# Segment sums of a graph network on one core: the gate's sums kept in PSUM by block, and TensorE's register loads of the attention sums joined sixteen at a time

## The chip, the cores and the metric

The kernel is one program on 1 core of one Trainium2 chip. The metric is the device time of an execution in microseconds (us); the kernel before takes 6610.93 us, the median of 3 runs (6610.65 to 6613.12).

## The reference, cut to what matters

Eight layers run one after the other on 3125 nodes of 256 values: four graph layers and four feed-forward layers. Three of the graph layers are attention layers (4, 1 and 8 heads), and the gate of one feed-forward layer is a small attention network over a second graph of 65536 edges. All four end in the same kind of sum over the edges that arrive at a node:

```python
mx = jax.ops.segment_max(logits, dst, num_segments=n_nodes)
ex = jnp.exp(logits - mx[dst])
denom = jax.ops.segment_sum(ex, dst, num_segments=n_nodes)
out = jax.ops.segment_sum((ex / denom[dst])[:, :, None] * xl[src], dst, num_segments=n_nodes)
...
# the gate, with four heads of four values
denom = jax.ops.segment_sum(ee, dst, num_segments=M)
agg = jax.ops.segment_sum(h[src] * alpha[:, :, None], dst, num_segments=M)
```

## The kernel before, in words

The edges of a graph are sorted by destination and cut into tiles of 128: T = 440 tiles in the first graph (`k.T`), 536 in the second (`k.T2`). They are laid out so that all edges of a tile go to one block of 128 nodes; there are NB = 25 blocks. The sum over a tile's edges is a matrix product on TensorE: a one-hot matrix (edge by node within the block) is the weights, the rows of the edges are what streams through.

**Attention sums** (`seg_mean`, line 1692) run three times: H = 4 and H = 1 in the first layer (one after 830 us, one after 1790 us), H = 8 in the seventh (after 5686 us). The tiles go in 110 groups of S = 4. For each group SyncE brings the rows back from DRAM (line 1750), VectorE weighs them (`weigh`, lines 1843, 1847 and 1849; for H = 1 the weight is in the one-hot instead), and the four one-hots are made, some by GpSimd and some by VectorE (`mark`, lines 1831 and 1834). How many GpSimd makes is `by_pool(i)`: 2 for H = 1, and 3 and 2 in turn otherwise. TensorE adds each tile straight into the PSUM bank of its block, `b % 8` (fp32; two matmul records per tile; line 172 is the helper that issues them). ScalarE empties a bank when the block's last tile is in (lines 1860, 1862).

Which bank a tile goes to is data, so TensorE's sequencer reads it into registers. `Offsets` (line 187) loads eight values in one call whenever t reaches a multiple of 8 (line 198). TensorE uses two such lists: `bank`, of int32, and `room`, of uint16, the semaphore value at which the bank is free. Both loads stand behind the waits of the group:

```python
pe.wait_ge(marked_p.sem, marked_p.at(i + 1))
...
for t in range(S * i, S * i + S):
    place, room_made = bank_of(t), room_for(t)
    pe.wait_ge(emptied.sem, room_made)
```

ScalarE loads `ends` (uint16, 25 values as 8, 8, 8 and 1) in the same way. `lists()` (line 1752) makes all three lists on VectorE at the start.

**The gate's sums** (`gate_sums`, line 3283) do the same for 24 values per edge of the second graph. The values are split into three bf16 parts (a cast on ScalarE, a difference on VectorE, a cast, a difference; eight chunks of Q = 67 tiles). TensorE runs three matmuls of 24 columns per tile into a place of the tile's own in PSUM; ScalarE copies eight tiles at a time back to `gs` (line 3338); VectorE then runs a scan over the tiles of each column (line 3370), in which `k.same` says whether a tile continues the block of the one before, and copies the last tile of each block to `acc` (line 3396, register offsets from `k.nend`). One-hots for eight tiles at a time are made on VectorE (line 429). Ahead of the first matmul stand the weighing of all tiles (line 3376) and the copies of L and M into `gs` (lines 3328 and 3329). While this goes on, GpSimd scatters pair counts for the next layer (line 183).

`finish_second` (line 2959) makes the second graph's lists `k.n12`, `k.same` and `k.nend`, before the third layer's sums. Every stage ends in `fence`, which all engines but GpSimd must reach.

Of the kernel before, what the change touches and what calls it, by code (L numbers as in the profile page):

```python
# [20 lines left out]
NB = 25  # L21
# [165 lines left out]
class Offsets:  # L187
# [6 lines left out]
    def __call__(self, t):  # L194
        if self.at != t // 8:
            self.at = t // 8
            n = min(8, self.offs.shape[1] - 8 * self.at)
            _, self.regs = self.k.nc.values_load_multi_w_load_instructions(
                self.offs[0:1, 8 * self.at:8 * self.at + n], engines=[self.engine], min_val=self.least, max_val=self.top,
                skip_runtime_bounds_check_because="a tile's block is at most 24 by construction")  # L200
        return self.regs[t % 8]

# [1489 lines left out]
def seg_mean(k, T, dl, ex, out, H, kept, W=D, least=1.0e-30, M=None, own=None, x=None):  # L1692
# [11 lines left out]
    with ExitStack() as es:  # L1704
# [8 lines left out]
        bank, room, ends = sb("bank", [1, T], I32), sb("room", [1, T], U16), sb("ends", [1, NB], U16)  # L1713
# [10 lines left out]
        bank_of = Offsets(k, PE_ENGINE, bank, 7 * 512)  # L1724
        room_for = Offsets(k, PE_ENGINE, room, emptied_all + 18, emptied_all)
# [9 lines left out]
        def by_pool(i):  # L1735
            return 2 if H == 1 else 3 - i % 2
# [15 lines left out]
        def lists():  # L1752


            vec.tensor_scalar(bank[:, :], k.blocks, 7, 9, ALU.bitwise_and,
                              ALU.logical_shift_left).then_inc(listed.sem, listed.up())
            vec.tensor_scalar(room[:, :], k.blocks, float(emptied_all - 7), float(emptied_all), ALU.add,
                              ALU.max).then_inc(listed.sem, listed.up())
            vec.tensor_scalar(ends[:, 0:NB - 1], k.first.st[0:1, 1:NB], float(summed_none), None,
                              ALU.add).then_inc(listed.sem, listed.up())  # L1760
            vec.memset(ends[:, NB - 1:NB], summed_none + T).then_inc(listed.sem, listed.up())
# [110 lines left out]
        def tensor():  # L1872
            n = (0 if mv is None else 1) + (2 if H > 1 else 0)
            if H == 1 or counts:
                pe.wait_ge(ones_set.sem, ones_set.at(1))
            pe.wait_ge(listed.sem, listed.at(4))
            pe.drain().then_inc(tile_summed.sem, tile_summed.up())
            for i in range(G):
                pe.wait_ge(marked_p.sem, marked_p.at(i + 1))
                pe.wait_ge(marked.sem, marked.at(i + 1))  # L1880
                pe.wait_ge(weighed.sem, weighed.at(n * (i + 1)))
                reloaded_rows(pe, i)
                for t in range(S * i, S * i + S):
                    place, room_made = bank_of(t), room_for(t)
                    pe.wait_ge(emptied.sem, room_made)
                    mm(k, k.sums[:, bass.ds(place, V1)], oh[:, t % (RO * S), :], g[:, rows_at(t), 0:V1].rearrange(
                        "p a c -> p (a c)"), start=False, stop=False).then_inc(tile_summed.sem, tile_summed.up())
# [1059 lines left out]
def second_lists(k):  # L2947
# [7 lines left out]
    k.same = sb("same", [128, T])  # L2955
    k.nend = sb("nend", [1, NB], I32)


def finish_second(k):
    nc = k.nc  # L2960
    vec = nc.vector
    e = k.second
    T = e.T
    with ExitStack() as e2:
        blk = k.alloc(e2)("blk", [128, T])
        tile_blocks(k, T, e.st, blk, ((12, k.n12[0:1, :]),))
        k.begin()
        vec.memset(k.same[:, 0:1], 0.0)
        vec.tensor_tensor(k.same[:, 1:T], blk[:, 1:T], blk[:, 0:T - 1], ALU.is_equal)
        vec.tensor_scalar(k.nend[:, :], e.st[0:1, 1:NB + 1], 24.0, -24.0, ALU.mult, ALU.add)  # L2970
        fence(k)
# [311 lines left out]
def gate_sums(k, T, gs, L, M, acc):  # L3283
# [5 lines left out]
    Lv = L.rearrange("p (h t) -> p h t", h=4)[:, :, 0:T]  # L3289
    Lt = L.rearrange("p (h t) -> p t h", h=4)[:, 0:T, :]  # L3290
    Mv = M.rearrange("p (h t) -> p h t", h=4)[:, :, 0:T]
    Q = T // 8
    with ExitStack() as es:
        sb = k.alloc(es)
        k.begin()
        oh = sb("oh", [128, 3, 128, 8], BF)
# [5 lines left out]
        summed, kept = k.sem("gate_tile_summed"), k.sem("gate_tiles_kept")  # L3302
        joined, scanned = k.sem("tops_joined"), k.sem("column_scanned")
        off = Offsets(k, DVE_ENGINE, k.nend, 24 * (T - 1))
        gf = gs[:, :, :].rearrange("p t c -> p (t c)")

        def tensor():
            for t in range(T):
                bk, q = (t // 8) % 8, t // Q
# [4 lines left out]
                if t % 8 == 0 and t >= 64:  # L3314
                    pe.wait_ge(kept.sem, kept.at(t // 8 - 7))
                for j in range(3):
                    ins = mm(k, k.ps[bk][:, 24 * (t % 8):24 * (t % 8) + 24], oh[:, (t // 8) % 3, :, t % 8],
                             parts[:, q % 2, t % Q, j, :], start=(j == 0), stop=(j == 2))
                ins.then_inc(summed.sem, summed.up())

        def values(q):
            return gs[:, Q * q:Q * (q + 1), :]

        def part(q, j):
            return parts[:, q % 2, :, j, :]

        def scalar():
            act.copy(gs[:, :, 16:20].rearrange("p t h -> p h t"), Lv).then_inc(joined.sem, joined.up())
            act.copy(gs[:, :, 20:24].rearrange("p t h -> p h t"), Mv).then_inc(joined.sem, joined.up())
            act.wait_ge(weighed.sem, weighed.at(1))  # L3330
            act.wait_ge(joined.sem, joined.at(2))
            cast_first(0)
            cast_second(0)
            for i in range(T + 8):
                t = i - 8
                if t >= 0 and t % 8 == 7:
                    act.wait_ge(summed.sem, summed.at(t + 1))
                    act.copy(gs[:, t - 7:t + 1, :].rearrange("p t c -> p (t c)"),
                             k.ps[(t // 8) % 8][:, 0:192]).then_inc(kept.sem, kept.up())
                if i < T and i % Q == 24 and i // Q < 7:  # L3340
                    cast_first(i // Q + 1)
                if i < T and i % Q == 40 and i // Q < 7:
                    cast_second(i // Q + 1)

        def cast_first(q):
            if q >= 2:
                act.wait_ge(summed.sem, summed.at(Q * (q - 1)))
            act.copy(part(q, 0), values(q)).then_inc(cast.sem, cast.up())

        def cast_second(q):  # L3350
            act.wait_ge(rests.sem, rests.at(q + 1))
            act.copy(part(q, 1), rest[:, q % 2, :, :]).then_inc(cast.sem, cast.up())
# [11 lines left out]
        def scan(r, c0, n):  # L3364
            first, last = 128 * r, T if r == 3 else 128 * (r + 1)
            vec.wait_ge(kept.sem, kept.at(last // 8))
            if r > 0:
                vec.wait_ge(scanned.sem, scanned.at(24 * r))
            for c in range(c0, c0 + n):
                vec.tensor_tensor_scan(gs[:, first:last, c], k.same[:, first:last], gs[:, first:last, c],  # L3370
                                       0.0 if r == 0 else gs[:, first - 1, c:c + 1], ALU.mult,
                                       ALU.add).then_inc(scanned.sem, scanned.up())

        def vector():
            g4 = gs[:, :, 0:16].rearrange("p t (h c) -> p t h c", h=4)
            vec.tensor_tensor(g4, g4, bc(Lt.unsqueeze(3), [128, T, 4, 4]), ALU.mult).then_inc(weighed.sem, weighed.up())
            vec.tensor_copy(dlb[:, :], k.dl2[:, :]).then_inc(rounded.sem, rounded.up())
            vec.wait_ge(rounded.sem, rounded.at(1))
            for q in range(3):
                onehots8(k, oh[:, q, :, :], dlb, 8 * q).then_inc(marked.sem, marked.up())  # L3380
            split_first(0)
            split_second(0)
            for i in range(T):
                if i < T and i % Q == 28 and i // Q < 7:
                    split_first(i // Q + 1)
                if i < T and i % Q == 48 and i // Q < 7:
                    split_second(i // Q + 1)
                if 24 <= i < T and i % 8 == 0:
                    vec.wait_ge(summed.sem, summed.at(i - 16))
                    onehots8(k, oh[:, (i // 8) % 3, :, :], dlb, i).then_inc(marked.sem, marked.up())  # L3390
                if i % 8 == 4 and i >= 160 and i % 128 >= 32 and i % 128 < 80:
                    scan(i // 128 - 1, 4 * (i % 128 // 8 - 4), 4)
            scan(3, 0, 24)
            vec.wait_ge(scanned.sem, scanned.at(96))
            for b in range(NB):
                step(k, vec.tensor_copy(acc[:, 24 * b:24 * (b + 1)], gf[:, bass.ds(off(b), 24)]))
# [1410 lines left out]
```

## Time and profile before

| | |
|---|---|
| median of 3 runs | 6610.93 us |
| the profiled execution's own time | 6617.07 us |
| its span, first to last instruction | 6615.8 us |
| mean granted TensorE clock | 0.821 of full speed |
| busy: TensorE matmul / weight load / VectorE / ScalarE / GpSimd | 72% / 52% / 55% / 18% / 65% |
| the three attention sums (window lengths) | 265, 222 and 265 us |
| the gate's sums, 3906.7 to 4070.4 us | 164 us |

The busy shares are means over many stages with different limits, so they say nothing about these four stretches. Read those by windows of their own. A register load is not counted as busy time; it shows as a `TENSOR_LOAD` of the engine's sequencer (PEldq, ACTq, DVEq).

### The profile page before, as it was taken

How to read it: one execution, taken by the hardware profiler on the slowest of the kernel's cores; microseconds unless marked ns; L12 is line 12 of the kernel's file. 1: busy time of each engine (PE TensorE's matmuls, PEld its weight loads, DVE VectorE, ACT ScalarE, POOL GpSimd, SP SyncE). 2: the span in 40 equal slices, each digit the busy share in tenths (PEclk: the TensorE clock that was granted, in tenths of full speed). 3: DMA queues.
4: the chain of work that ended last, by engine and by line, in shares of the span. 5: the costliest groups of instructions: out<-in, count | busy, mean ns of one | idle time of the engine just before them, and what ended most of it. 6: DMA issues, size and time to landing. Idle time of an engine off the chain costs nothing. (4 is left out here: it accounts for less than half of the span.)

```text
span 6615.8 us, 74353 instructions
## 1 busy us (share of the span) xinstructions
PE 4764.8 (72%) x22237; PEld 3458.7 (52%) x22237; DVE 3615.3 (55%) x7758; ACT 1170.7 (18%) x2867; POOL 4280.8 (65%) x4994
## 2 busy tenths in 40 slices
PE   2677576867696796555777743899966998574997
PEld 2555454655574544444544433788833444363665
DVE  8787777787636457855111158310246665765223
ACT  5222111222105210000111121100022323101110
POOL 0577596577686786776777776678754776690221
PEclk9889898988898797786888855999986555795998
DMA  7577564667681143332433332344444777463102
GB/s 302 167 231 233 177 214 137 201 224 233 203 259 48 33 152 88 100 106 73 115 103 104 93 26 81 120 139 148 143 102 147 234 240 232 149 216 129 32 31 79
DMA packets 475480, 966.76 MB, mean 146 GB/s; under 512 B 105248, under 2 KB 314349, under 8 KB 465254
## 3 DMA queue, kind: packets, MB, share of 16 engines
q1 hardware_dynamic: 336406, 666.89, 29.9%
q0 software_dynamic: 138704, 295.09, 16.9%
q8 instruction: 212, 3.47, 0.2%
q14 instruction: 158, 1.29, 0.1%
HBM read 666.85 MB, written 294.24 MB: 145 GB/s over the span
## 5 line engine op out<-in xcount | busy, mean ns | idle before, releaser
L172 PE MATMUL ps<-g,oh 128*128 128x265 f32 (+3 forms) x3520 | 937.6, 425 | 407.1 <-issue 310.9
L176 POOL DMA_INDIRECT g<-xl_g,src_m x880 | 856.8, 974 | 399.6 <-issue 253.4
L172 PEld LDWEIGHTS ps<-g,oh 128*128 128x128 f32 x3520 | 726.8, 212 | 615.2 <-issue 430.4
L172 PE MATMUL ps<-g,ident 128*128 128x256 f32 x1760 | 501.5, 435 | 274.3 <-DMA g<-xl_g,src_m 274.2
L176 POOL DMA_INDIRECT wide<-gat_rows,src_n x536 | 509.1, 950 | 163.5 <-issue 162.8
L172 PE MATMUL ps<-w,hT 128*128 (+2 forms) x1808 | 487.6, 417 | 175.3 <-ACT hT L3171 175.3
L1834 POOL TENSOR_SCALAR oh<-iof,dl_m 128x128 f32<-128x128 f32 x550 | 524.7, 972 | 136.0 <-ACTq L130 77.3
L176 POOL DMA_INDIRECT gk<-h,src_m x440 | 432.2, 982 | 198.0 <-issue 131.7
L172 PEld LDWEIGHTS ps<-g,ident 128*128 128x128 f32 x1760 | 358.6, 214 | 365.6 <-DMA g<-xl_g,src_m 315.1
L176 POOL DMA_INDIRECT g<-hx_rel,xtyp x440 | 439.2, 998 | 152.1 <-issue 133.8
L183 POOL DMA_INDIRECT pair_counts<-pair_count,pair_spot x416 | 451.6, 1086 | 124.1 <-POOL pair_spot L2042 119.4
L176 POOL DMA_INDIRECT attr<-attr_rows,attr_spot x440 | 432.9, 984 | 128.5 <-POOL attr_spot L1036 120.1
L172 PEld LDWEIGHTS ps<-w,hT 128*128 128x128 f32 (+1 forms) x1808 | 354.8, 205 | 294.7 <-ACT hT L3171 221.4
L1928 DVE TENSOR_SCALAR ohT<-rowb,pidx 128x512 bf16<-128x512 bf16 x464 | 167.8, 366 | 585.3 <-PE ps L172 560.2
L2198 DVE TENSOR_TENSOR ps<-r,ps 128x512 f32<-128x512 f32 x440 | 283.6, 690 | 199.9 <-ACT r L2142 199.0
L2142 ACT ACTIVATE r<-ps 128x512 f32<-128x512 f32 x440 | 238.9, 595 | 866.2 <-PE ps L172 858.3
L172 PE MATMUL ps<-xr,ohT 128*128 x2640 | 356.2, 288 | 23.0 <-issue 9.3
L172 PE MATMUL ps<-h,ohT 128*128 x1320 | 361.9, 413 | 13.0 <-issue 13.0
L176 POOL DMA_INDIRECT xt<-two_rows,node x56 | 54.2, 968 | 460.1 <-PE ps L4576 325.3
L172 PEld LDWEIGHTS ps<-xr,ohT 128*128 128x128 bf16 x2640 | 274.8, 104 | 109.4 <-issue 40.3
L1664 DVE TENSOR_TENSOR h<-h,ps 128x256 f32 x440 | 185.3, 421 | 188.3 <-PE ps L172 129.3
L2166 DVE TENSOR_TENSOR r<-ps,attb 128x512 f32<-128x512 f32 x440 | 281.0, 680 | 0.1
(643 smaller groups left out, 8864.4 us busy)
## 6 DMA issues: line engine op xcount, KB each, us to landing
kept_g<-g SPq DMA_DIRECT2D x220, 512.0 KB, 3.2
g<-kept_g SPq DMA_DIRECT2D x220, 512.0 KB, 4.8
C<-pair_counts SPq DMA_DIRECT2D x50, 1600.0 KB, 6.9
kept_h<-gk SPq DMA_DIRECT2D x110, 528.0 KB, 3.3
g<-kept_h SPq DMA_DIRECT2D x110, 528.0 KB, 4.4
rowb<-dst_rows_m SPq DMA_DIRECT2D x81, 512.0 KB, 5.8
pair_counts<-zeros SPq DMA_DIRECT2D x25, 1600.0 KB, 38.6
hx_rel<-tb SPq DMA_DIRECT2D x200, 128.0 KB, 1.8
```

The source lines that it names most:

```text
L172: return k.nc.tensor.matmul(out, lhsT, rhs, start=start, stop=stop, skip_group_check=True)
L176: return k.nc.gpsimd.indirect_dma_start(out=out, out_offset=None, in_=table, in_offset=bass.IndirectOffsetOnAxis(ap=index, axis=0), oob_is ...
L183: return k.nc.gpsimd.indirect_dma_start(out=table, out_offset=bass.IndirectOffsetOnAxis(ap=index, axis=0), in_=in_, in_offset=None, oob_is ...
L1664: vec.tensor_tensor(d, d, bank(t), ALU.add).then_inc(added.sem, added.up())
L1834: ins = engine.tensor_scalar(place, k.iof[:, :], dl[:, t:t + 1], None, ALU.is_equal)
L1928: vec.tensor_scalar(self.oh[:, i % self.R, :], self.rowb[:, c % 2, 512 * (i % 4):512 * (i % 4) + 512], self.k.pidx[:, 0:1], None, ALU.is_e ...
L2142: act.activation(half(i, u), rows(i, u), ACT.Copy, scale=0.2).then_inc(scaled.sem, scaled.up())
L2166: ins = vec.tensor_tensor(r[:, i % 3, 2 * u:2 * u + 2, :], rows(i, u).rearrange("p (t c) -> p t c", t=2), bc(att[:, :].unsqueeze(1), [128, ...
L2198: ins = vec.tensor_tensor(rows(i, u), half(i, u), rows(i, u), ALU.max)
```

## The change

Four edits:

- `Banks` takes the place of TensorE's two `Offsets`. `bank` and `room` now lie in one uint16 tile, `places`, eight and eight in turn, and one call loads sixteen registers. It is called for a group's four tiles before the group's waits; it loads at every second group.
- `by_pool` gives 2 in all three layers, so GpSimd and VectorE make two one-hots each.
- `gate_sums` runs one matmul of 72 columns per tile (the three parts side by side), added up in PSUM at column 128 b of block b, with a register offset per tile (`k.n128`, int32, eight to a load). The copies back, the scans and the 25 copies go; seven reductions from PSUM end it. PSUM is cleared first, and weighing and joining go chunk by chunk.
- `finish_second` makes `k.n128` in place of `k.same` and `k.nend`, with one fence less.

```diff
+class Banks:
+    def __init__(self, k, places, top):
+        self.k, self.places, self.top, self.at = k, places, top, None
+    def __call__(self, t):
+        if self.at != t // 8:
+            self.at = t // 8
+            _, self.regs = self.k.nc.values_load_multi_w_load_instructions(
+                self.places[0:1, self.at, :, :].rearrange("p s t -> p (s t)"), engines=[PE_ENGINE], min_val=0,
+                max_val=self.top, skip_runtime_bounds_check_because="a tile's block is at most 24 by construction")
+        return self.regs[t % 8], self.regs[8 + t % 8]
...
-        bank, room, ends = sb("bank", [1, T], I32), sb("room", [1, T], U16), sb("ends", [1, NB], U16)
+        places, ends = sb("places", [1, T // 8, 2, 8], U16), sb("ends", [1, NB], U16)
+        slot = sb("slot", [1, T // 8, 8], I32)
+        bank, room = places[:, :, 0, :], places[:, :, 1, :]
...
-            return 2 if H == 1 else 3 - i % 2
+            return 2
...
+            step(k, vec.tensor_scalar(slot[:, :, :], blocks, 7, 9, ALU.bitwise_and, ALU.logical_shift_left))
+            after_steps(k, vec)
+            vec.tensor_scalar(bank, slot[:, :, :], 1.0, None, ALU.mult).then_inc(listed.sem, listed.up())
...
             for i in range(G):
+                places_of = [banks(t) for t in range(S * i, S * i + S)]
                 pe.wait_ge(marked_p.sem, marked_p.at(i + 1))
                 pe.wait_ge(marked.sem, marked.at(i + 1))
                 pe.wait_ge(weighed.sem, weighed.at(n * (i + 1)))
                 reloaded_rows(pe, i)
                 for t in range(S * i, S * i + S):
-                    place, room_made = bank_of(t), room_for(t)
+                    place, room_made = places_of[t % S]
                     pe.wait_ge(emptied.sem, room_made)
...
         def tensor():
+            pe.wait_ge(cleared.sem, cleared.at(1))
             for t in range(T):
...
-                for j in range(3):
-                    ins = mm(k, k.ps[bk][:, 24 * (t % 8):24 * (t % 8) + 24], oh[:, (t // 8) % 3, :, t % 8],
-                             parts[:, q % 2, t % Q, j, :], start=(j == 0), stop=(j == 2))
+                ins = mm(k, k.sums[:, bass.ds(off(t), 72)], oh[:, (t // 8) % 4, :, t % 8],
+                         parts[:, q % 2, t % Q, :, :].rearrange("p j c -> p (j c)"), start=False, stop=False)
+                if t % 8 == 7 or t % Q == Q - 1:
+                    ins.then_inc(summed.sem, summed.up())
...
         def scalar():
+            for q in range(P):
+                s = tiles(q)
+                if q == 0:
+                    act.copy(k.sums[:, 0:128 * NB], bc(k.iof[:, 0:1], [128, 128 * NB])
+                             ).then_inc(cleared.sem, cleared.up())
+                act.copy(gs[:, s, 16:20].rearrange("p t h -> p h t"), Lv[:, :, s]).then_inc(joined.sem, joined.up())
+                act.copy(gs[:, s, 20:24].rearrange("p t h -> p h t"), Mv[:, :, s]).then_inc(joined.sem, joined.up())
...
         def vector():
+            weigh(0)
...
+            mark(0)
             split_first(0)
+            mark(1)
+            weigh(1)
             split_second(0)
+            for i in range(2, T // 8):
+                mark(i)
+                q, r = divmod(8 * i, Q)
+                if q + 1 < P:
+                    if 16 <= r < 24:
+                        split_first(q + 1)
+                    if 32 <= r < 40:
+                        split_second(q + 1)
+                    if 48 <= r < 56 and q + 2 < P:
+                        weigh(q + 2)
+            vec.wait_ge(summed.sem, summed.now())
+            for b in range(0, NB, 4):
+                n = min(4, NB - b)
+                of = k.ps[b // 4][:, 0:128 * n].rearrange("p (b x) -> p b x", b=n)[:, :, 0:72]
+                step(k, vec.tensor_reduce(v[:, b:b + n, :], of.rearrange("p b (j c) -> p b c j", j=3), AX, ALU.add))
```

## Rows read from the trace of the kernel before

**Rows 1.** The page: the span
```profile
span 6615.8 us, 74353 instructions
```

**Rows 2.** Stretches: us; busy of PE, PEld, DVE, ACT, POOL; PEclk; DMA; GB/s
```profile
835.00:1100.00 265.00, 209.05 (x863) 160.91 (x864) 196.11 (x500) 21.04 (x47) 260.20 (x275) 0.97 0.70 218
1795.00:2017.00 222.00, 203.96 (x866) 161.20 (x867) 78.01 (x318) 17.86 (x48) 177.54 (x217) 0.99 0.83 256
5690.00:5955.00 265.00, 209.11 (x868) 162.00 (x869) 187.48 (x384) 18.55 (x49) 261.32 (x271) 0.98 0.71 222
2527.00:3100.00 573.00, 314.46 (x976) 243.91 (x974) 383.36 (x813) 0.73 (x1) 431.13 (x434) 0.77 0.35 100
3988.00:4052.00 64.00, 48.91 (x772) 47.55 (x770) 50.52 (x83) 18.88 (x39) 55.58 (x55) 0.50 0.02 2
```

**Rows 3.** Register loads (line 198), whole run: ns min/median/max, first and last start
```profile
L198 ACTq TENSOR_LOAD <-ends x12: 268/1710/1920, 835.9 to 5953.4; - x12
L198 DVEq TENSOR_LOAD <-nend x4: 310/594/597, 4064.6 to 4069.6; - x4
L198 PEldq TENSOR_LOAD <-n x67: 587/591/1508, 3173.9 to 3853.4; - x67
```

**Rows 4.** TensorE's register loads in the layers of H = 1, 4 and 8
```profile
L198 PEldq TENSOR_LOAD <-bank x55: 587/591/601, 1794.2 to 2013.9; - x55
L198 PEldq TENSOR_LOAD <-room x55: 1922/1927/1940, 1794.8 to 2014.6; - x55
...
L198 PEldq TENSOR_LOAD <-room x55: 1921/1928/1947, 841.6 to 1099.2; - x55
...
L198 PEldq TENSOR_LOAD <-room x55: 1921/1926/1945, 5692.4 to 5952.0; - x55
```

**Rows 5.** TensorE's timeline (H = 1), then line 172 there and in `gate_logits`
```profile
1902.77 3.75 PE L172 MATMUL ps<-g,oh 128*128 128x258 f32 x16 [0.29 <-issue]
...
L172 PEldq FUSED_REGOPS  x8: 37/37/37, 1902.7 to 1903.9; - x8
...
L172 PEldq FUSED_REGOPS  x4: 37/37/37, 3303.6 to 3304.0; - x4
```

**Rows 6.** H = 4: one-hots, TensorE's timeline (915:935), then groups of 820:1100
```profile
L1834 POOL TENSOR_SCALAR oh<-iof,dl_m x24: 597/684/1343, 913.9 to 934.4; 128x128 f32<-128x128 f32 x24
L1834 DVE TENSOR_SCALAR oh<-iof,dl_m x14: 279/286/388, 915.0 to 933.7; 128x128 f32<-128x128 f32 x14
...
920.63 3.85 PE L172 MATMUL ps<-g,oh 128*128 128x265 f32 x16 [0.65 <-issue]
...
L1847 DVE TENSOR_TENSOR g<-g,L 128x1024 f32<-128x1024 f32 x110 | 138.7, 1261 | 4.9 <-DMA g<-kept_g 4.8
L1855 ACT COPY ps<-iof 128x4096 f32<-128x4096 f32 x1 | 3.6, 3576 | 1.2 <-DVEq L129 1.2
```

**Rows 7.** Gate's sums: tiles `gs`, `parts` and `oh`
```profile
L3328 ACT COPY gs<-L x1: 5550/5550/5550, 3906.7 to 3906.7; 128x2144 f32<-128x2144 f32 x1
L3376 DVE TENSOR_TENSOR gs<-gs,L x1: 9091/9091/9091, 3906.8 to 3906.8; 128x8576 f32<-128x8576 f32 x1
L3348 ACT CAST parts<-gs x8: 1533/1536/1537, 3917.7 to 4023.2; 128x1608 bf16<-128x1608 f32 x8
L3356 DVE TENSOR_TENSOR rest<-gs,parts x8: 1824/1834/1834, 3919.3 to 4024.9; 128x1608 f32<-128x1608 f32 x8
...
L172 PE MATMUL ps<-parts,oh x1608: 210/213/242, 3924.7 to 4051.7; 128*128 128x24 bf16 x179
...
L429 DVE TENSOR_TENSOR oh<-io,dlb x67: 676/685/752, 3916.2 to 4047.6; 128x1024 bf16<-128x1024 bf16 x67
```

**Rows 8.** Gate's sums, the end of the timeline, then a wait after it (4071:4400)
```profile
4052.29 12.25 DVE L3370 TENSOR_TENSOR_SCAN gs<-same,gs 128x152 f32<-128x152 f32 x24 [4.00 <-ACT gs L3338]
...
4070.39 0.26 DVE L144 TENSOR_SCALAR rden<-acc 128x100 f32<-128x100 f32 x1 [0.21 <-PEq L131]
...
POOL attr_spot L1036 <- DVEq L129: 76.4, 1, 76.4
```

More of the change, by code:

```diff
@@ L1723, in seg_mean @@
         summed_none, emptied_all = tile_summed.now() + 1, emptied.now() + 1
-        bank_of = Offsets(k, PE_ENGINE, bank, 7 * 512)
-        room_for = Offsets(k, PE_ENGINE, room, emptied_all + 18, emptied_all)
+        banks = Banks(k, places, 7 * 512)
         end_of = Offsets(k, ACT_ENGINE, ends, summed_none + T, summed_none)
@@ L1752, in lists @@
         def lists():
-            vec.tensor_scalar(bank[:, :], k.blocks, 7, 9, ALU.bitwise_and,
-                              ALU.logical_shift_left).then_inc(listed.sem, listed.up())
-            vec.tensor_scalar(room[:, :], k.blocks, float(emptied_all - 7), float(emptied_all), ALU.add,
+            blocks = k.blocks.rearrange("p (g t) -> p g t", t=8)
+            step(k, vec.tensor_scalar(slot[:, :, :], blocks, 7, 9, ALU.bitwise_and, ALU.logical_shift_left))
+            after_steps(k, vec)
+            vec.tensor_scalar(bank, slot[:, :, :], 1.0, None, ALU.mult).then_inc(listed.sem, listed.up())
+            vec.tensor_scalar(room, blocks, float(emptied_all - 7), float(emptied_all), ALU.add,
                               ALU.max).then_inc(listed.sem, listed.up())
@@ L2954, in second_lists @@
     k.n12 = sb("n12", [1, T], I32)
-    k.same = sb("same", [128, T])
-    k.nend = sb("nend", [1, NB], I32)
+    k.n128 = sb("n128", [1, T], I32)
 def finish_second(k):
-    nc = k.nc
-    vec = nc.vector
     e = k.second
-    T = e.T
     with ExitStack() as e2:
[L2965 to L2971, printed above, removed]
+        blk = k.alloc(e2)("blk", [128, e.T])
+        tile_blocks(k, e.T, e.st, blk, ((12, k.n12[0:1, :]), (128, k.n128[0:1, :])))
 class GateRows(Scores):
@@ L3288, in gate_sums @@
     vec, act, pe = nc.vector, nc.scalar, nc.tensor
[L3289 to L3292, printed above, removed]
+    Lv = L.rearrange("p (h t) -> p h t", h=4)
+    Lt = L.rearrange("p (h t) -> p t h", h=4)
+    Mv = M.rearrange("p (h t) -> p h t", h=4)
+    Q, P = T // 8, 8
     with ExitStack() as es:
@@ L3295, in gate_sums @@
         k.begin()
-        oh = sb("oh", [128, 3, 128, 8], BF)
+        oh = sb("oh", [128, 4, 128, 8], BF)
         dlb = sb("dlb", [128, T], BF)
@@ L3301, in gate_sums, with tiles, values, part @@
         marked, split_made, rounded = k.sem("onehots_made"), k.sem("values_split"), k.sem("digits_rounded")
[L3302 to L3305, printed above, removed]
+        summed, joined, cleared = k.sem("gate_tile_summed"), k.sem("tops_joined"), k.sem("sums_cleared")
+        off = Offsets(k, PE_ENGINE, k.n128, 24 * 128)
+        v = acc.rearrange("p (b c) -> p b c", b=NB)
+        def tiles(q):
+            return slice(Q * q, Q * (q + 1))
+        def values(q):
+            return gs[:, tiles(q), :]
+        def part(q, j):
+            return parts[:, q % 2, :, j, :]
         def tensor():
+            pe.wait_ge(cleared.sem, cleared.at(1))
             for t in range(T):
-                bk, q = (t // 8) % 8, t // Q
+                q = t // Q
                 if t % 8 == 0:
@@ L3313, in tensor @@
                     pe.wait_ge(split_made.sem, split_made.at(q + 1))
-                if t % 8 == 0 and t >= 64:
-                    pe.wait_ge(kept.sem, kept.at(t // 8 - 7))
-                for j in range(3):
-                    ins = mm(k, k.ps[bk][:, 24 * (t % 8):24 * (t % 8) + 24], oh[:, (t // 8) % 3, :, t % 8],
-                             parts[:, q % 2, t % Q, j, :], start=(j == 0), stop=(j == 2))
-                ins.then_inc(summed.sem, summed.up())
-        def values(q):
-            return gs[:, Q * q:Q * (q + 1), :]
@@ L3324, in part @@
-        def part(q, j):
-            return parts[:, q % 2, :, j, :]
-        def scalar():
[L3328 to L3352, printed above, removed]
+                ins = mm(k, k.sums[:, bass.ds(off(t), 72)], oh[:, (t // 8) % 4, :, t % 8],
+                         parts[:, q % 2, t % Q, :, :].rearrange("p j c -> p (j c)"), start=False, stop=False)
@@ new lines, in tensor, with summed_tile @@
+                if t % 8 == 7 or t % Q == Q - 1:
+                    ins.then_inc(summed.sem, summed.up())
+        def summed_tile(t):
+            return sum(1 for u in range(t + 1) if u % 8 == 7 or u % Q == Q - 1)
+        def scalar():
+            for q in range(P):
[5 more added lines that the diff above has]
+                act.copy(gs[:, s, 20:24].rearrange("p t h -> p h t"), Mv[:, :, s]).then_inc(joined.sem, joined.up())
+                act.wait_ge(weighed.sem, weighed.at(q + 1))
+                act.wait_ge(joined.sem, joined.at(2 * q + 2))
+                if q >= 2:
+                    act.wait_ge(summed.sem, summed.at(summed_tile(Q * (q - 1) - 1)))
+                act.copy(part(q, 0), values(q)).then_inc(cast.sem, cast.up())
+                act.wait_ge(rests.sem, rests.at(q + 1))
+                act.copy(part(q, 1), rest[:, q % 2, :, :]).then_inc(cast.sem, cast.up())
@@ L3354, in split_first, with weigh @@
+        def weigh(q):
+            s = tiles(q)
+            g4 = gs[:, s, 0:16].rearrange("p t (h c) -> p t h c", h=4)
+            vec.tensor_tensor(g4, g4, bc(Lt[:, s, :].unsqueeze(3), [128, Q, 4, 4]),
+                              ALU.mult).then_inc(weighed.sem, weighed.up())
         def split_first(q):
@@ L3362, in split_second, with mark @@
                               ALU.subtract).then_inc(split_made.sem, split_made.up())
[L3364 to L3372, printed above, removed]
+        def mark(i):
+            if i >= 4:
+                vec.wait_ge(summed.sem, summed.at(summed_tile(8 * i - 25)))
+            onehots8(k, oh[:, i % 4, :, :], dlb, 8 * i).then_inc(marked.sem, marked.up())
@@ L3374, in vector @@
         def vector():
-            g4 = gs[:, :, 0:16].rearrange("p t (h c) -> p t h c", h=4)
-            vec.tensor_tensor(g4, g4, bc(Lt.unsqueeze(3), [128, T, 4, 4]), ALU.mult).then_inc(weighed.sem, weighed.up())
+            weigh(0)
             vec.tensor_copy(dlb[:, :], k.dl2[:, :]).then_inc(rounded.sem, rounded.up())
             vec.wait_ge(rounded.sem, rounded.at(1))
-            for q in range(3):
-                onehots8(k, oh[:, q, :, :], dlb, 8 * q).then_inc(marked.sem, marked.up())
+            mark(0)
@@ L3381, in vector @@
             split_first(0)
+            mark(1)
+            weigh(1)
             split_second(0)
[L3383 to L3396, printed above, removed]
+            for i in range(2, T // 8):
[8 more added lines that the diff above has]
+                        weigh(q + 2)
```

## The prediction

> **What bounds the kernel now.** The attention sums and the gate's sums are four stretches closed off by fences, so what each gains or loses goes one for one into the 6615.8 us [rows 1]. I read the windows first, to see the busiest engine of each stretch. With 4 and 8 heads it is GpSimd, 260 and 261 us of 265 [rows 2]: it makes five of eight one-hots, and one takes 597 ns alone and up to 1343 ns beside VectorE's two-input weighing [rows 6]. TensorE has gaps there (0.65 us before a burst of 3.85 us [rows 6]).
>
> With one head no engine fills the window: TensorE 204 us and GpSimd 178 of 222 [rows 2]. The gap is one of 0.29 us before each burst of eight tiles, by "issue" [rows 5], so I looked at the sequencer. There are 55 calls of each register load, 54 intervals apart: (2014.6 - 1794.8)/54 = 4.07 us per eight tiles [rows 4]. Two loads are in it, `bank` 0.59 us and `room` 1.93 us; 4.07 - 2.52 = 1.55 us is left for eight address computations, the waits and the matmuls' issue [rows 4, 5]. That adds up to the whole cycle: **with H = 1 TensorE's sequencer is the bound**, and its queue hides all but 0.3 us of it. For 4 and 8 heads the same loads give cycles of (1099.2 - 841.6)/54 = 4.77 and (5952.0 - 5692.4)/54 = 4.81 us [rows 4], so the sequencer's 4.07 has 0.7 us to spare.
>
> The two loads bring eight values each and differ threefold. What differs is the type: `bank` is int32, `room` uint16. ScalarE's `ends`, uint16 too, take 1.71 us for eight and 0.27 for one, or 0.206 us per further register; VectorE's `nend`, int32, take 0.594 and 0.310, or 0.041 [rows 3].
>
> **The register loads.** The change makes `bank` uint16 as well and loads 16 uint16 registers at once. No row has that width. From below: were it as the int32 loads, 0.59 + 8 x 0.041 = 0.92 us. From above: twice `room`, 3.86 us. Between lie 1.93 + 8 x 0.206 = 3.58 by ScalarE's slope, and 3.8 if `room`'s own slope is (1.93 - 0.27)/7 = 0.237. I take 3.85, since `room` is the nearest row, of the same engine and type. The cycle is then 3.85 + 1.5 = 5.35 us (one load's handover less). The sequencer works in order, so placing the load ahead of the waits hides the waits, not the load; matmuls already queued run on, but eight tiles are 3.75 us of them [rows 5] and the sequencer needs 5.35. So all three layers become bound by it:
> - H = 1: 54 x (5.35 - 4.07) = +69 us
> - H = 4: 54 x (5.35 - 4.77) = +31 us
> - H = 8: 54 x (5.35 - 4.81) = +29 us
>
> At each start the first load no longer follows the first waits. Before, 2.52 us stood behind them three times; I take -5 together, bounds -8 and 0. Sum: **+124 us**; with 3.58 us it is 54 x (1.01 + 0.31 + 0.27) - 5 = +81.
>
> "DMA: Bandwidth & Descriptors" of the Trainium skill (Latency and other measured facts) gives a floor of about 600 ns for `tensor_load` and says the compiler unrolls to spread it. The int32 loads agree with it (0.59 us for eight); the uint16 ones don't (1.93).
>
> **One-hots two and two.** GpSimd loses half a one-hot per group, VectorE gains one of 0.29 us [rows 6]. With a cycle of 5.35 us neither engine ends last, so it costs and brings nothing. `lists` gets one operation and a step more: +1 for three layers.
>
> **The gate's sums** take 4070.4 - 3906.7 = 163.7 us [rows 7, 8]. *Head*: matmuls begin at 3924.7, 18.0 us in, behind 9.09 us of weighing and 5.55 us of copies (twice). After: clearing 3200 columns, 3.58 x 3200/4096 = 2.8 [rows 6]; two copies of an eighth, 1.4 to 1.8; then cast, difference, cast, difference, 1.53 + 1.83 + 1.53 + 1.83 = 6.7 [rows 7]; with handovers 12 (bounds 11 to 14). *Middle*: 3924.7 to 4051.9, 127.2 us before. After, per eight tiles: TensorE's array does one matmul of 72 columns for three of 24; today's 1608 take 127.2 us with their waits, 0.079 each [rows 7], so eight tiles need 0.6 us (as one of today's) to 1.9 (as three). VectorE 0.69 + (2 x 1.83 + 9.09/8)/8.4 = 1.26. The sequencer, new on this path: a load of int32 registers, 0.59 [rows 3], and an address per tile; three intervals of those took 0.4 us, 0.13 each, so 1.07 [rows 5]; 1.7 with handovers, and I take the sequencer as the longest. 67 x 1.7 = 114 us; bounds 67 x 1.5 and 67 x 2.1 (0.59 with the 1.5 of the attention cycle), 100 to 140. *Tail*: 18.5 us before (a wait of 4.00, scans of 12.25, copies). After: seven reductions of 288 elements; 100 elements took 0.26 [rows 8], so about 0.4 each, 3 in all (to 5). Sum 12 + 114 + 3 = 129: **-35 us** (bounds -50 to -5).
>
> What this uncovers: GpSimd's scatters run beside it, and it idles 76.4 us before its next work [rows 8], more than the 35 us taken from its cover. `finish_second` drops three short operations and a fence: -1 (bounds 0 and -2).
>
> **Sum**: +124 + 1 - 35 - 1 = +89 us. The profiled execution took 6617.1 us, so it would take 6706; the median of the runs shown is 6.1 us lower, and 6611 + 89 = **6700 us**.
>
> **The rivals.** *A, wide loads are cheap* (the other side): sixteen values of 2 bytes are as many bytes as eight int32, and if that is what counts, the load takes 0.6 to 0.9 us. The sequencer then needs 2.4 us and is out of the way. H = 1 falls to TensorE's 3.5: -31 us; 4 and 8 heads to about 4.1 (GpSimd's four one-hots, two of 0.60 and two of 1.34, are 3.9; here the sharing pays): -36 and -38. With -36 for the rest, 6611 - 141 = 6470. For it: int32's slope. Against: 165 loads of `room` at 1.92 to 1.95, and `ends`. It decides at a load of 3.3 us: below, the whole change gains. Chance 0.13.
>
> *B, in between*: the load costs about 3.2 us, the cycle 4.7; +34 - 4 - 6 - 5 - 35 = -16, so 6595 to 6625. Against: `room` alone shows 0.24 per register. Chance 0.03. "Runtime: NRT & Kernel Launch" of the Trainium skill (Instruction fetch mechanics) states about 200 ns per register even in bulk, for loads from HBM; sixteen are 3.2 us, an estimate by that page, and this rival.
>
> *C, TensorE's clock falls*: with 3.5 us of work in 5.35 the granted clock could drop to 1.2 GHz; eight tiles then take 7.0 us, up to 54 x 3 x 1.65 = +267 more, 6967. For: 0.77 in the stretch 2527 to 3100 with TensorE 55% busy. Against: 0.97 to 0.99 in all three layers, though TensorE idles a fifth of the time with 4 and 8 heads [rows 2]. Chance 0.04.
>
> **How the numbers follow.** The forecast has 0.80. Its own bounds: the load at 3.58 (-43) or two loads with their handover (+8), the gate +30 or -15, a clock that falls now and then (+30): 6630 to 6755. A, half of B and all of C are outside it, and little of the forecast's own 0.80, so I leave the range there. About 0.2%, 13 us, is what a measurement of this kernel can tell from no change. Faster 0.15 (A, most of B), same 0.02, slower 0.83.
>
> **What would show it.** Right: a TENSOR_LOAD of `places` of 3.6 to 3.9 us, 55 per layer, 5.35 us apart in all three layers, alike whatever the heads; TensorE's idle time by "issue", near 1.7 us per eight tiles; GpSimd and VectorE waiting for TensorE; gate's matmuls from about 12 us in, 1.7 us per eight tiles, clock 0.50. Wrong: a load under 3.3 us, or cycles that differ between the layers.

## The result and the profile after

The changed kernel takes 6679.15 us, the median of 6 runs (6677.23 to 6693.38), against 6614.49 us for the kernel before beside it (6610.65 to 6622.44): a ratio of 1.0101 by all the runs, 95% interval 1.0088 to 1.0114 (the two medians alone give 1.0098), so 65 us slower. Its profiled execution took 6687.45 us with a span of 6686.2, 70 us more than that of before.

The register loads first, by line and layer (duration min/median/max in ns, first and last start in us), in the order H = 4, 1, 8. They answer to [rows 4].

```profile
L213 PEldq TENSOR_LOAD <-places x55: 3782/3790/3815, 837.8 to 1121.8; - x55
...
L213 PEldq TENSOR_LOAD <-places x55: 3782/3794/3816, 1815.5 to 2099.3; - x55
...
L213 PEldq TENSOR_LOAD <-places x55: 3782/3789/3983, 5738.8 to 6022.4; - x55
```

The load of sixteen uint16 registers takes 3.79 us, and the three layers have the same cycle whatever their heads: (1121.8 - 837.8)/54 = 5.26, (2099.3 - 1815.5)/54 = 5.26 and (6022.4 - 5738.8)/54 = 5.25 us for eight tiles, where it was 4.77, 4.07 and 4.81. Three layers with different work on VectorE and GpSimd that run at one speed have a bound that none of that work sets.

The windows of the same layers and of the gate's middle (columns as in [rows 2]) show that no engine fills them any more:

```profile
837.00:1125.00 288.00, 210.27 (x864) 161.26 (x864) 205.09 (x554) 20.04 (x48) 241.40 (x219) 0.98 0.64 201
1815.00:2100.00 285.00, 202.19 (x856) 159.47 (x857) 80.85 (x333) 19.26 (x47) 179.05 (x219) 0.98 0.65 203
5738.00:6025.00 287.00, 208.84 (x864) 161.77 (x864) 193.50 (x443) 19.86 (x47) 239.86 (x219) 0.98 0.66 208
4050.00:4110.00 60.00, 41.97 (x302) 36.26 (x301) 41.68 (x49) 16.56 (x14) 50.70 (x62) 0.50 0.02 2
```

TensorE is busy for 210, 202 and 209 us of 285 to 288, GpSimd for at most 241 where it had 260 of 265. The granted clock is 0.98 in all three layers, so TensorE's idle time, 27% to 29% of these windows, did not lower it.

How the idle time looks needs care. First TensorE's timeline with one head and the last VectorE line before its first burst, then the waits of the same layer (us in total, times, longest):

```profile
1903.88 3.75 PE L172 MATMUL ps<-g,oh 128*128 128x258 f32 x16 [1.47 <-DVE g L1861]
1909.09 3.75 PE L172 MATMUL ps<-g,oh 128*128 128x258 f32 x16 [1.46 <-DVE g L1861]
...
1903.03 0.16 DVE L1861 COPY g<-M 128x4 f32<-128x4 f32 x1
...
PEld ps L172 <- issue: 108.6, 53, 9.7
PE ps L172 <- DVE g L1861: 76.7, 51, 1.7
```

The burst of eight tiles is 3.75 us as before, the gap ahead of it 1.47 us in place of 0.29 [rows 5]. The weight loads' gap is put down to "issue", but the matmuls' to "DVE g", VectorE's copy of M, of which the last ended at 1903.19, 0.7 us before the burst at 1903.88. A register load shows no semaphore, so a wait for one is not named here: the gap goes to a semaphore that had been met before. Only the sequencer's own records show the load.

The gate's sums after: tiles, then the end of the timeline.

```profile
L3361 DVE TENSOR_TENSOR gs<-gs,L x8: 1261/1268/1274, 3999.2 to 4086.3; 128x1072 f32<-128x1072 f32 x8
L3348 ACT COPY gs<-L x8: 851/852/854, 4001.9 to 4083.2; 128x268 f32<-128x268 f32 x8
L3354 ACT CAST parts<-gs x8: 1532/1534/1538, 4003.5 to 4092.2; 128x1608 bf16<-128x1608 f32 x8
...
L172 PE MATMUL ps<-parts,oh x536: 274/278/284, 4011.4 to 4118.1; 128*128 128x72 bf16 x179
...
4115.71 1.09 PE L172 MATMUL ps<-parts,oh 128*128 128x72 bf16 x8 [0.49 <-issue]
4117.29 1.09 PE L172 MATMUL ps<-parts,oh 128*128 128x72 bf16 x8 [0.49 <-issue]
4118.42 2.42 DVE L3402 TENSOR_REDUCE acc<-ps 128x96 f32<-128x288 f32 x7 [5.63 <-PE ps L172]
4121.05 0.26 DVE L144 TENSOR_SCALAR rden<-acc 128x100 f32<-128x100 f32 x1 [0.21 <-PEq L131]
```

They run from 3999.2 to 4121.05 us, 121.9 in place of 163.6 (before, counted in the same way from VectorE's first operation, at 3906.8). The first matmul comes 12.2 us in (18.0 before), the middle takes 107 us (127.2), and from the last matmul's end, at 4118.38, to the next stage's first operation it is 2.7 us (18.5). Eight tiles take 1.58 us: a burst of 1.09 and a gap of 0.49 that is "issue", the int32 load.

GpSimd's slack behind its scatters shrank with them, from 76.4 us [rows 8] to this (a wait of the stretch after the gate's sums), and nothing was uncovered:

```profile
POOL attr_spot L1051 <- DVEq L129: 48.7, 1, 48.7
```

### The profile page after: what moved, and what is told of

It is laid out like the page before. It is cut to its first block and busy times, and to the rows that moved or that the text cites. A ratio compares the mean times of both kernels' runs of the same rounds, so it can differ in the third digit from the quotient of the medians.

```text
span 6686.2 us, 72392 instructions
## 1 busy us (share of the span) xinstructions
PE 4741.1 (71%) x21165; PEld 3422.6 (51%) x21165; DVE 3589.2 (54%) x7762; ACT 1155.8 (17%) x2815; POOL 4221.3 (63%) x4884
## 5 line engine op out<-in xcount | busy, mean ns | idle before, releaser
L1852 POOL TENSOR_SCALAR oh<-iof,dl_m 128x128 f32<-128x128 f32 x440 | 483.7, 1113 | 220.0 <-PE ps L172 88.7
```

Source lines behind the costliest of these rows:

```text
L1852: ins = engine.tensor_scalar(place, k.iof[:, :], dl[:, t:t + 1], None, ALU.is_equal)
```

## The experiments

The theory: the attention sums became slower because sixteen uint16 registers take 3.8 us to load, which makes TensorE's in-order sequencer the bound of all three layers; the gate's sums and the shared one-hots are gains. The rivals were that the width or the new place of the load, or the sharing, costs the time. Each kernel was timed beside the kernel before in the same session; that one gave 6604 to 6606 us there (6614 beside the changed kernel), so I compare each kernel's difference from it. The changed kernel's is +65.

**The same sixteen registers as int32 (e1_int32).** The maximum in the wait keeps it from ever standing against a value below one.

```diff
-        places, ends = sb("places", [1, T // 8, 2, 8], U16), sb("ends", [1, NB], U16)
+        places, ends = sb("places", [1, T // 8, 2, 8], I32), sb("ends", [1, NB], U16)
...
-                    pe.wait_ge(emptied.sem, room_made)
+                    pe.wait_ge(emptied.sem, smax(room_made, 1))
```

> The kernel after, with `bank` and `room` as int32: still sixteen registers in one load, still ahead of the waits; each wait is against max(value, 1), one more register operation per tile. Theory (the uint16 type sets the load's time, and the load sets the cycle): the load takes 0.9 to 1.0 us in place of 3.79, the sequencer needs at most 0.95 + 1.5 + 0.9 for the maxima = 3.3 us and is no longer the bound; H = 1 runs at TensorE's 3.5 us per eight tiles, 4 and 8 heads at about 4.1 (GpSimd and VectorE). 55 x (1.75 + 1.15 + 1.15) = 223 us less than after: about 6460 us. Rival (sixteen registers at once are slow whatever their type): the load stays above 3 us and the time at 6650 to 6700.

Measured: 6478.94 us, -127 us against before (ratio 0.9811, 0.9795 to 0.9828). The loads by layer (4, 1, 8 heads), then windows in the layers of 4 and 1 heads:

```profile
L214 PEldq TENSOR_LOAD <-places x55: 1101/1106/1118, 832.9 to 1066.6; - x55
...
L214 PEldq TENSOR_LOAD <-places x55: 1101/1105/1122, 1755.7 to 1945.6; - x55
...
L214 PEldq TENSOR_LOAD <-places x55: 1101/1106/1278, 5570.1 to 5812.4; - x55
...
860.00:1020.00 160.00, 148.20 (x605) 109.89 (x604) 140.59 (x378) 12.96 (x34) 160.00 (x151) 1.00 0.78 248
1760.00:1950.00 190.00, 190.00 (x865) 164.69 (x865) 77.93 (x318) 17.57 (x47) 174.32 (x214) 0.99 0.93 298
```

The load falls from 3.79 to 1.11 us (0.9 to 1.0 expected) with the width unchanged, and the cycles to 4.33, (1945.6 - 1755.7)/54 = 3.52 and 4.49 us. With one head TensorE is busy in all of 190 us. The rival of the width is out. The other two layers came down less far than the 4.1 expected: GpSimd is busy in all of the 160 us with 4 heads.

**Eight registers at a time again, but ahead of the waits (e2_two_loads).**

```diff
-        banks = Banks(k, places, 7 * 512)
+        bank_of = Offsets(k, PE_ENGINE, bank, 7 * 512)
+        room_for = Offsets(k, PE_ENGINE, room, emptied_all + 18, emptied_all)
...
-                places_of = [banks(t) for t in range(S * i, S * i + S)]
+                places_of = [(bank_of(t), room_for(t)) for t in range(S * i, S * i + S)]
```

> The kernel after, with TensorE's two loads as before (int32 `bank` and uint16 `room`, eight registers each), but ahead of the waits; one-hots shared two and two and the gate's sums as after. Theory (the load's time is what made it slower): loads of 0.59 and 1.93 us, a sequencer cycle of 4.07 us that bounds all three layers alike, or 4.1 to 4.3 with 4 and 8 heads if GpSimd ends last; 54 x (1.19 + 1.1 + 1.1) = 183 us less than after, about 6495 us. Rival (loads ahead of the waits, or one-hots two and two, cost the time): cycles stay near 5.2 us and the time above 6640.

Measured: 6506.85 us, -100 us (0.9845, 0.9828 to 0.9861).

```profile
L198 PEldq TENSOR_LOAD <-rooms x55: 1922/1927/1947, 836.1 to 1067.6; - x55
...
L198 PEldq TENSOR_LOAD <-rooms x55: 1922/1927/1947, 1757.9 to 1978.9; - x55
...
L198 PEldq TENSOR_LOAD <-rooms x55: 1922/1927/1943, 5605.7 to 5842.5; - x55
```

The cycles are 4.29, 4.09 and 4.39 us: with one head the sequencer's 4.07 of before, with 4 and 8 a little over it. So neither the place ahead of the waits nor the sharing is what costs the time. By itself this run does not say whether the type or the number of registers does, since it changes both; e1 and e6 do.

**The gate's part alone (e3_gate_only).** The kernel after with `seg_mean` as before.

```diff
-        banks = Banks(k, places, 7 * 512)
+        bank_of = Offsets(k, PE_ENGINE, bank, 7 * 512)
+        room_for = Offsets(k, PE_ENGINE, room, emptied_all + 18, emptied_all)
...
-            return 2
+            return 2 if H == 1 else 3 - i % 2
```

> The kernel before with the gate's sums and their lists alone as after; the attention sums untouched. Theory: the gate's stretch shrinks from 163.7 to 122 us, one for one in the time, since the scatters on GpSimd stay covered: 6614 - 42 = 6572 us, and the three attention cycles stay at 4.77, 4.07 and 4.81 us. Rival (part of the gate's gain is given back by what follows): above 6585 us.

Measured: 6570.55 us, -36 us (0.9940, 0.9923 to 0.9956). The first operation of the gate's sums and the first after them:

```profile
L3357 DVE TENSOR_TENSOR gs<-gs,L x8: 1261/1268/1274, 3903.6 to 3990.8; 128x1072 f32<-128x1072 f32 x8
...
4025.71 0.26 DVE L144 TENSOR_SCALAR rden<-acc 128x100 f32<-128x100 f32 x1 [0.21 <-PEq L131]
```

The stretch is 4025.7 - 3903.6 = 122.1 us, 41.5 less than before. The interval of the ratio (-51 to -29 us) holds that, so no give-back is seen. The attention cycles, with code that is the same as before, are 4.80, 4.07 and 4.86 (4.77, 4.07 and 4.81 before): they vary by some 0.05 us between profiles.

**The sharing alone (e4_shared_only).** The kernel before with:

```diff
-            return 2 if H == 1 else 3 - i % 2
+            return 2
```

> The kernel before with nothing changed but by_pool: two one-hots on GpSimd and two on VectorE for every group. Theory (GpSimd bounds the layers of 4 and 8 heads before, the sequencer stands at 4.07 close behind): cycles fall from 4.77 and 4.81 to 4.1 to 4.3 us, H = 1 stays at 4.07; 54 x (0.57 + 0.61) = 64 us less, about 6550 us. Rival (VectorE, with one more one-hot beside the weighing, blocks GpSimd for as long as it relieves it): cycles stay at 4.6 us or more and the time within 20 us of before.

Measured: 6551.02 us, -55 us (0.9916, 0.9900 to 0.9933).

```profile
L198 PEldq TENSOR_LOAD <-room x55: 1922/1926/1947, 840.3 to 1070.2; - x55
...
L198 PEldq TENSOR_LOAD <-room x55: 1922/1927/1942, 1763.8 to 1984.2; - x55
...
L198 PEldq TENSOR_LOAD <-room x55: 1922/1927/1947, 5654.3 to 5889.4; - x55
```

Cycles of 4.26, 4.08 and 4.35 us. The sharing is worth 0.5 us per eight tiles in two layers, with the two loads of before in place. With e1's shorter load the same two layers are slower than here, by 0.07 and 0.13 us (4.33 and 4.49); no run says why. Its -55 with the gate's -36 to -42 makes -91 to -97, and e2, which has both and the early loads, shows -100.

**`room` alone as int32 in the kernel before (e6_before_int32).**

```diff
-sb("bank", [1, T], I32), sb("room", [1, T], U16), sb("ends", [1, NB], U16)
+sb("bank", [1, T], I32), sb("room", [1, T], I32), sb("ends", [1, NB], U16)
...
-                    pe.wait_ge(emptied.sem, room_made)
+                    pe.wait_ge(emptied.sem, smax(room_made, 1))
```

> The kernel before with only `room` turned into int32 (two loads of eight as before, behind the waits, one-hots three and two, the gate as before; each wait is against max(value, 1)). Theory (the type sets the load's time at eight registers too, and only the layer of H = 1 stands on the sequencer): `room` loads in 0.59 us in place of 1.93; the H = 1 cycle falls from 4.07 to TensorE's 3.5 us, the others stay near 4.77 and 4.81; 54 x 0.55 = 30 us less, about 6577 us. Rival (the second of two loads in a row is slow whatever its type): `room` stays at 1.9 us and the time at that of before.

Measured: 6578.80 us, -27 us (0.9959, 0.9945 to 0.9974).

```profile
L199 PEldq TENSOR_LOAD <-room x55: 586/587/601, 840.7 to 1102.6; - x55
...
L199 PEldq TENSOR_LOAD <-room x55: 587/587/616, 1795.5 to 1985.6; - x55
...
L199 PEldq TENSOR_LOAD <-room x55: 586/587/608, 5654.9 to 5917.5; - x55
```

Eight int32 registers take 0.59 us, second in a row or not. With one head the cycle falls from 4.07 to (1985.6 - 1795.5)/54 = 3.52 us, and the other two stay with GpSimd: 4.85 and 4.86. So the kernel before already paid for one uint16 list, in the one layer that GpSimd did not bound.

**A further load (e5_extra_load, e9_second_load).** The first form loaded eight registers that nothing read:

```diff
+        again = Offsets(k, PE_ENGINE, k.off24, 24 * 24)
...
+                again(S * i)
```

> The kernel after, with one more load of eight int32 registers on TensorE beside each load of sixteen; nothing reads them. Theory (the sequencer is the bound and loads add up on it one after the other): all three attention cycles grow by one load with its handover, 0.59 + 0.06 = 0.65 us, from 5.26 to 5.91; 3 x 54 x 0.65 = 105 us more than after, about 6785 us. Rival (the wide load is waited for by nobody for its whole length, something else sets 5.26 us): cycles grow by less than 0.3 us and the time by under 50 us.

Measured: 6678.35 us, +72 us (1.0110, 1.0093 to 1.0127), with cycles of 5.25 to 5.26. This run is inconclusive: the list's loads in the trace number 220, as in the changed kernel without the edit, and none of them lies in the attention sums (they fall in 233 to 763, 1235 to 1763 and 5088 to 5621 us).

```profile
L198 PEldq TENSOR_LOAD <-offs_m x220: 587/762/1749, 233.4 to 5620.8; - x110
```

Nothing was added to the attention sums, so the load whose registers nobody reads was left out of the program. The second form reads one of them, a place that is the same number:

```diff
+        again = Offsets(k, PE_ENGINE, slot[:, :, :].rearrange("p g t -> p (g t)"), 7 * 512)
...
+                if i % 2 == 0:
+                    places_of[0] = (again(S * i), places_of[0][1])
```

> The kernel after, with a second load of eight int32 registers on TensorE for every eight tiles, whose first value is used as the place of the first tile (the same number, so nothing else changes). Theory (the sequencer is the bound and its loads add up): the three attention cycles grow by 0.59 us and a handover of 0.06, from 5.26 to 5.91; 3 x 54 x 0.65 = 105 us more than after, about 6785 us. Rival (something else sets 5.26 us): cycles grow by less than 0.3 us, the time by under 50 us.

Measured: 6787.58 us, +183 us (1.0275, 1.0258 to 1.0292), 119 more than the changed kernel's +65.

```profile
L198 PEldq TENSOR_LOAD <-slot x165: 585/591/610, 840.8 to 6126.4; - x165
...
L213 PEldq TENSOR_LOAD <-places x55: 3788/3795/3822, 836.9 to 1156.7; - x55
...
L213 PEldq TENSOR_LOAD <-places x55: 3788/3797/3828, 1851.7 to 2172.0; - x55
...
L213 PEldq TENSOR_LOAD <-places x55: 3789/3795/3978, 5802.0 to 6122.5; - x55
```

The added load takes 0.59 us, and the cycles grow to 5.92, 5.93 and 5.94 us, by 0.66 to 0.68 each: the load and its handover, in full, in all three layers.

**The load behind the waits again (e7_behind_waits).** The kernel after with:

```diff
-                places_of = [banks(t) for t in range(S * i, S * i + S)]
...
-                    place, room_made = places_of[t % S]
+                    place, room_made = banks(t)
```

> The kernel after with the load of sixteen moved behind the group's waits again. Theory (once the sequencer is the bound the group's waits are met before it comes to them, so the place matters at the three starts alone): cycles stay at 5.26 us, the time grows by 0 to 8 us, about 6683 us. Rival (loading ahead of the waits brings time in every cycle): cycles grow by 0.1 us or more, over 16 us in all.

Measured: 6684.44 us, +79 us (1.0118, 1.0101 to 1.0134; the interval overlaps that of the changed kernel).

```profile
L213 PEldq TENSOR_LOAD <-places x55: 3782/3790/3824, 838.6 to 1121.9; - x55
...
L213 PEldq TENSOR_LOAD <-places x55: 3782/3792/3816, 1815.0 to 2098.8; - x55
...
L213 PEldq TENSOR_LOAD <-places x55: 3783/3791/4003, 5733.5 to 6017.3; - x55
```

The cycles are 5.25, 5.26 and 5.26 us, so the place of the load changes nothing inside a layer. The starts show in the profiles' layer lengths, from the first operation of `lists` to ScalarE's last copy out of PSUM: with 4, 1 and 8 heads 1129.7 - 832.9 = 296.8, 2106.5 - 1810.5 = 296.0 and 6025.1 - 5728.5 = 296.6 us here, and 1129.9 - 835.6 = 294.3, 2107.3 - 1813.3 = 294.0 and 6030.5 - 5736.7 = 293.8 us in the changed kernel. The place ahead of the waits saves 2.0 to 2.8 us at each start, 7 in all, within the 0 to 8 expected.

**The gate's list as uint16 (e11_gate_uint16).** The kernel after with:

```diff
-    k.n128 = sb("n128", [1, T], I32)
+    k.n128 = sb("n128", [1, T], U16)
```

> The kernel after, with the gate's list of places (`n128`) as uint16 in place of int32: the same eight registers per load. Theory (the gate's middle, 1.60 us per eight tiles, is the sequencer's too, and the type of a register list sets its load): the load grows from 0.59 to 1.93 us, the cycle to 2.93, 67 x 1.34 = 90 us more in the gate's sums (122 to 212 us), about 6770 us. Rival (VectorE's or ScalarE's splitting sets the gate's pace): the gate's sums grow by under 40 us.

Measured: 6762.01 us, +158 us (1.0236, 1.0219 to 1.0253), 93 more than the changed kernel's.

```profile
L198 PEldq TENSOR_LOAD <-n x67: 1916/1919/1935, 4000.7 to 4194.2; - x67
...
L3361 DVE TENSOR_TENSOR gs<-gs,L x8: 1259/1270/1274, 3989.2 to 4133.6; 128x1072 f32<-128x1072 f32 x8
...
4200.04 0.26 DVE L144 TENSOR_SCALAR rden<-acc 128x100 f32<-128x100 f32 x1 [0.21 <-PEq L131]
```

The load takes 1.92 us in place of 0.59, the sums 4200.0 - 3989.2 = 210.8 us in place of 121.9: 67 x 1.33 = 89 more. The gate's middle is the sequencer's as well.

**Fewer one-hots on GpSimd (e8_pool_less, e10_pool_one).** Both are e1 with another `by_pool`, since e1 had GpSimd busy all the time:

```diff
-            return 2
+            return 2 if H == 1 else 1 + i % 2
```

> The kernel of e1 (int32 registers), with GpSimd making one and two one-hots in turn in the layers of 4 and 8 heads, VectorE three and two. GpSimd was busy 199 of 200 us in e1 there, at a cycle of 4.33 to 4.49 us. Theory (GpSimd is the bound of these layers once the loads are short): its work falls by a quarter to about 3.3 us per eight tiles, VectorE's grows by one one-hot to about 4.1 and becomes the bound: cycles of 4.1 to 4.25, 20 to 35 us less than e1, about 6450 us. Rival (VectorE was as much the bound as GpSimd): cycles of 4.4 us or more, no gain or a loss against e1's 6479.

Measured: 6414.51 us, -191 us (0.9708, 0.9692 to 0.9725). The loads with 4 and 8 heads, then a window in each:

```profile
L214 PEldq TENSOR_LOAD <-places x55: 1101/1107/1127, 832.8 to 1043.0; - x55
...
L214 PEldq TENSOR_LOAD <-places x55: 1101/1107/1277, 5551.8 to 5750.8; - x55
...
860.00:1020.00 160.00, 158.04 (x672) 124.14 (x671) 160.00 (x459) 14.49 (x38) 160.00 (x125) 1.00 0.86 276
5570.00:5740.00 170.00, 170.00 (x754) 140.60 (x754) 169.60 (x420) 15.99 (x42) 140.49 (x143) 1.00 0.88 302
```

The cycles are (1043.0 - 832.8)/54 = 3.89 and (5750.8 - 5551.8)/54 = 3.69 us, lower than either theory had it. VectorE, GpSimd and TensorE are now busy almost all of the time with 4 heads, TensorE all of it with 8. This version beats both kernels. One step further:

```diff
-            return 2
+            return 2 if H == 1 else 1
```

> The kernel of e1 (int32 registers), with GpSimd making one one-hot of every group in the layers of 4 and 8 heads, VectorE three. In e8 (one and two in turn) VectorE was busy the whole of 860 to 1020 us at a cycle of 3.89 us, and TensorE the whole of 5570 to 5740 us at 3.69. Theory (VectorE is the bound by now, GpSimd is not): one more one-hot of 0.25 us on VectorE lengthens the cycles to about 4.1 and 3.9 us, 54 x 0.4 = 20 us more than e8, about 6435 us. Rival (GpSimd, held up by each weighing, still ends last): cycles fall toward TensorE's 3.6 us, about 6400 us.

Measured: 6423.98 us, -180 us (0.9730, 0.9714 to 0.9747).

```profile
L214 PEldq TENSOR_LOAD <-places x55: 1101/1105/1124, 834.1 to 1047.9; - x55
...
L214 PEldq TENSOR_LOAD <-places x55: 1101/1106/1277, 5554.1 to 5758.1; - x55
...
860.00:1020.00 160.00, 157.36 (x657) 120.84 (x656) 160.00 (x492) 13.72 (x36) 121.59 (x82) 1.00 0.87 270
```

Cycles of 3.96 and 3.78 us, 0.07 and 0.09 more than in e8, with GpSimd busy for 122 of 160 us and VectorE for all of them. VectorE ends last there. The cycles grew by less than the 0.2 us expected: by the mean durations in the same 160 us VectorE's work per group rose from 2.41 to 2.47 us only, since its two small copies took 0.16 and 0.18 us in place of 0.21 each. Why they did is not shown. The two times' intervals overlap; the cycles say that one and two in turn is the better split.

## Why the prediction was right, point by point

The forecast was 6700 us in a range of 6630 to 6755, slower with a chance of 0.83; measured were 6679.

- **The sequencer as the bound.** Right. The load was put at 3.85 us from twice `room` and measured 3.79; the cycle at 5.35 and measured 5.26 in all three layers. The three terms were +69, +31 and +29. The profiles give 54 x 1.19 = +64, 54 x 0.49 = +26 and 54 x 0.45 = +24. Both the load and the remaining 1.5 us (1.47) were a little too high. e1 and e9 show the cause in both directions. That sixteen registers would cost twice eight was a choice between bounds of 0.92 and 3.86 us, by the nearest row; no row of before had that width.
- **The starts and `lists`.** Five us were set off for loads ahead of the first waits, and one us was added for `lists`. Right: measured as in e7, the three layers of before are 270.1, 230.2 and 271.4 us long, so the change adds 24.1 + 63.8 + 22.4 = 110 us, 4 less than the cycles alone.
- **One-hots two and two cost and bring nothing.** Right for this change. In e4, without the long load, the same edit is worth 55 us, so the change hid a gain of its own behind its loss.
- **The gate's sums.** -35 forecast, -42 in the profiles. The head was right (12), the tail too (2.7 for 3); the middle was 1.60 us per eight tiles where the step had 1.7, since addresses and handovers took 1.0 us and not 1.1. That the sequencer sets it is shown by e11.
- **What is uncovered.** Nothing: GpSimd still idles 48.7 us.
- **The sum.** The profiled executions differ by 70 us, the medians by 65, for a forecast of 89. The attention cycles were put 15 us too high and the gate's gain 7 us too low, 22 together; the rest of the program, put at -1, came out some 2 us longer, which makes the difference of 19. No run says where these 2 us are. The two large misses point the same way, so the forecast does not owe its place in the range to errors that cancel.
- **Rival A** (wide loads are cheap) fell on its premise that bytes count; the runs show that registers and their type do. Its price was close: it gave 141 us less than before, and e1, where the load is in fact short, 127 less, though with 4.33 and 4.49 us in two layers for its 4.1 (GpSimd needs more than the row of single one-hots said) and 3.52 in the third.
- **Rival B** (about 0.2 us per register) fell: it is (3.79 - 1.93)/8 = 0.233 us. "Runtime: NRT & Kernel Launch" of the Trainium skill (Instruction fetch mechanics), with about 200 ns per register even in bulk for loads from HBM, is near that for uint16 but does not hold for the int32 loads here, 1.11 us for sixteen; all of these lists lie in on-chip memory.
- **Rival C** (the clock) fell: 0.98 granted in all three layers with TensorE busy for 71% to 73%.
- **The floor of a load.** The floor of about 600 ns that the prediction quotes from "DMA: Bandwidth & Descriptors" of the Trainium skill, and finds in the int32 loads, fits the loads of eight int32 registers. It is no floor for fewer registers: [rows 3] have 0.310 us for one int32 register and 0.27 us for one of uint16. No term of the sum used it.
- **What would show it.** One sign was wrong: TensorE's idle time was to be named "issue", and the matmuls' was named after a VectorE instruction that had ended before. It was also shorter, 1.47 us for the 1.7 that the sign had.

## What to carry to other kernels

Add up what an engine's sequencer does in one turn of the loop, register loads above all; when that sum equals the cycle, the engine is bound by its own instruction stream even if it looks busy for 90% of the time. Where a sequencer is that close to the bound, register lists belong in int32: in these runs eight registers cost 0.59 us so and 1.93 us as uint16. Joining two loads saves next to nothing when each register is paid for (3.79 us for twice 1.93, 1.11 for twice 0.59). Before an edit that is meant to relieve one engine is judged, look whether another edit of the same change has put a new bound above it: taken one by one, the gate's sums (-36 us) and the sharing (-55 us) were gains here, and the joined uint16 load was the loss (+65 us with it, -100 in e2 without it).

## What the runs showed of the hardware that was not expected

- A register load on TensorE is priced by type and count: int32 0.59 us for eight and 1.11 for sixteen (0.065 per further register), uint16 1.93 and 3.79 (0.233). Why a narrower type is slower the runs don't tell.
- GpSimd's one-hots, in the layer of 4 heads: with five per eight tiles the cycle was 4.77 us, with four 4.26 to 4.33, with three 3.89. In the last of these VectorE is never idle either, so that step may be cut short by VectorE. One one-hot less brings 0.4 to 0.5 us, not far from its 0.6 us alone [rows 6], and some 1.8 to 2.1 us remain for two groups; a mean of 1.06 us for each one-hot (160 us for 151 in e1) would have promised more than that per step. That the rest is what VectorE's two weighings, of 1.26 us each, hold GpSimd up for fits the trace but was not isolated.
